# Attention beside mixture of experts on Trainium2: projections, their copies and TensorE's tiles of sums at other steps

## The chip, the cores and the metric

The kernel runs on one core of one Trainium2 chip. The metric is the device time of one execution in microseconds (us). TensorE (PE) multiplies matrices, VectorE (DVE), ScalarE (ACT) and GpSimd (POOL) work on tiles, SyncE (SP) issues most of the DMAs. Each engine runs its own list of instructions in order; they wait for each other by semaphores.

## The reference

One layer on x of shape (1, 256, 64, 64): 4096 positions of 256 channels. An attention with 8 heads of 32 channels, its residual, then a mixture of 8 experts of which each position takes 2, and its residual.

```python
xf = layernorm_over_channels(x).reshape(b, c, hw)          # 256 x 4096
q, k, v = split(w_qkv @ xf)                                # 8 heads, d = 32
q, k = l2norm(q), l2norm(k)
attn = softmax(einsum('bhsd,bhtd->bhst', q, k) * temperature)   # 4096 x 4096 a head
out = w_proj @ einsum('bhst,bhtd->bhsd', attn, v)
x = x + out
t = tokens(x); n = layernorm(t)
h = silu(n @ w1[e]) * (n @ w3[e]); y = h @ w2[e]           # top 2 of 8 experts, gated
t = t + sum_of_two(gate * y)
```

## The kernel before

Phase A (lines 73 to 362) normalises x, makes q, k and v and lays them out; q and k are kept as a high and a low half of 16 bits each, so that the scores are a float16 product of 98 rows. Phase B (from line 365) is the attention. Phase C routes the positions and runs the experts, with weights and inputs in 16 bit halves too. The change touches phase B alone.

Phase B goes over 8 chunks of 512 queries (W = 512, NW = 8). Each chunk has two halves, f = 0 and f = 1, the first and the last four heads. A half has 32 steps (NT), one for each tile of 128 keys; so a chunk has 64 steps (STEPS). The first chunk is written out, the other seven are one loop body of 64 steps written out. In a step:

- TensorE makes the scores of four heads (line 443, 16 products of 32 keys by 512 queries) in two parts of two heads. It works ahead: at step i it makes the parts 2i+3 and 2i+4, that is the second part of step i+1 and the first of step i+2, after a wait for both exponentials of step i. Three sets of two PSUM banks hold them (SETS). At the step before the last of a chunk it takes the second of these parts after the values.
- ScalarE takes the exponential of each part (line 565, two a step) into one of four buffers (Pb, NP = 4). Before it writes the buffer of step i it waits until TensorE and VectorE are done with step i-4.
- TensorE multiplies the exponentials with V and adds them up over the 32 steps in a PSUM bank, 6 for f = 0 and 7 for f = 1 (`values`, line 452).
- VectorE adds the exponentials into a running sum of 128 x 2048 (line 622; a copy at the first step, line 619), for the denominators. For four steps of each half (PE_TILES = 13, 18, 23, 28) it doesn't: there TensorE multiplies the exponentials with ones into the other bank (line 459, inside `values`), and VectorE goes on to the next step. ScalarE waits for VectorE only where the step i-4 isn't one of these.

What is left of a half is done during the next one, at fixed steps of it (`leftovers`, and the same constants in the lists of ScalarE and VectorE): ScalarE copies the result of the half at step 1 (AT_TAKE, line 546); TensorE makes the total of VectorE's sums at 3 (AT_TOTAL, line 466); VectorE adds TensorE's own sums at 4 (line 587); TensorE turns the denominators at 5 (line 472), VectorE inverts them at 6 (line 591); TensorE turns the result at 8 (line 478) and VectorE multiplies both at 8 (line 599). ScalarE copies the sums that TensorE made in this half at step 29 (AT_SUMS, line 552); the values of the next half wait for that copy.

A chunk's result is projected during the first half of the next chunk (`project`, lines 490 and 492, with the residual of x added by products with the identity), in two parts after the values of TensorE's steps 9 and 11 (AT_PROJ). ScalarE copies each part to X1 after its exponentials of steps 10 and 12 (AT_X1, line 540). The second part waits for the first copy, since both use bank 7; the first tile of ones of a first half waits for the second copy, and that of a second half for the normalised result of the first. After the second part SyncE loads the residual of the next chunk. The last chunk's leftovers stand behind the loop.

All steps are fixed when the kernel is built; there is no planner. The functions below share the names above.

Of the kernel before, what the change touches and what calls it, by code (L numbers as in the profile page):

```python
# [15 lines left out]
NH, D = 8, 32  # L16
# [4 lines left out]
NT = S // P  # L21
# [343 lines left out]
def phase_b(nc, sb, sem, ps, x_v, ident, ones, sel, wpt, K8, V, QS, Q8, X1, st, mv, q_first):  # L365

    STEPS = 2 * NT
    HALVES = 2 * STEPS
    NP = 4
    AT_TAKE, AT_TOTAL, AT_ADD = 1, 3, 4  # L370
    AT_DEN, AT_INVERT, AT_TURN, AT_NORM = 5, 6, 8, 8
    AT_PROJ, AT_X1, AT_SUMS = (9, 11), (10, 12), 29
    PE_TILES = (13, 18, 23, 28)
    SETS = 3

    def summed(i):

        return sum(k % NT not in PE_TILES for k in range(i))

    VH = summed(NT)  # L380

    with ExitStack() as c:
        Pb = sb("Pb", [P, NP, HALF, W], F32, c)
# [8 lines left out]
        x_in, scored, expd, pv_done, v_sum, pesum_copied, totalled, den_added, den_ps, den_rec, att_copied, att_t, att_ready, proj_ps, x1_ready, stat = [  # L392
            sem(n, c) for n in ("xr_in", "scored", "expd", "pv_done", "v_sum", "pesum_copied", "totalled", "den_added", "den_ps", "den_rec", "att_copied", "att_t",
                                "att_ready", "proj_ps", "x1_ready", "stat")]

        def bank(f):
            return 6 + f

        def score_banks(h):
            return 2 * (h % HALVES % SETS)  # L400

        with nc.Block() as block:  # L402
# [27 lines left out]
            def _(pe):  # L430
# [16 lines left out]
                def values(n, i, first):  # L447
                    f, t = divmod(i, NT)
                    if t == 0 and not (first and f == 0):
                        pe.wait_ge(pesum_copied, 2 * n + f)  # L450
                    for j in range(HALF):
                        m = pe.matmul(ps[j * D:(j + 1) * D, bank(f)], V[:, t, (f * HALF + j) * D:(f * HALF + j + 1) * D], Pb[:, i % NP, j], start=t == 0, stop=t == NT - 1)  # L452
                    if t in PE_TILES:
                        if t == PE_TILES[0] and f:
                            pe.wait_ge(att_ready, TW * (2 * n + 1))
                        if t == PE_TILES[0] and not f and not first:
                            pe.wait_ge(x1_ready, 2 * n)
                        for j in range(HALF):
                            m = pe.matmul(ps[j * D:(j + 1) * D, bank(1 - f)], ones[:, 0:D], Pb[:, i % NP, j], start=t == PE_TILES[0], stop=t == PE_TILES[-1])  # L459
                    m.then_inc(pv_done, 1)  # L460

                def total(n, f):
# [73 lines left out]
            @block.scalar  # L536
            def _(s):
                def x1_copy(n, h):
                    s.wait_ge(proj_ps, 2 * n + h + 1)
                    s.activation(X1[:, bass.ds(n * TW + 2 * h, 2), :], ps[:, bank(1)].rearrange("p (a c) -> p a c", a=2), ACT.Copy).then_inc(x1_ready, 1)  # L540

                def take(n, f, first=False):
                    s.wait_ge(pv_done, (2 * n + f + 1) * NT)
                    if not first:
                        s.wait_ge(att_t, 2 * n + f)
                    s.activation(att[:], ps[:, bank(f)], ACT.Copy).then_inc(att_copied, 1)

                def take_sums(n, f, first=False):
                    s.wait_ge(pv_done, (2 * n + f) * NT + PE_TILES[-1] + 1)
                    if not first:  # L550
                        s.wait_ge(den_ps, 2 * n + f)
                    s.activation(pesums[:], ps[:, bank(1 - f)], ACT.Copy).then_inc(pesum_copied, 1)

                def chunk(n, first=False):
                    for i in range(STEPS):
                        f, t = divmod(i, NT)
                        if i >= NP or not first:

                            s.wait_ge(pv_done, n * STEPS + i - NP + 1)
                            if (i - NP) % NT not in PE_TILES:  # L560
                                s.wait_ge(v_sum, 2 * VH * n + (summed(i - NP + 1) if i >= NP else summed(i - NP + 1 + STEPS) - 2 * VH))
                        for a in range(2):
                            s.wait_ge(scored, n * HALVES + 2 * i + a + 1)
                            at = score_banks(2 * i + a)
                            s.activation(Pb[:, i % NP, 2 * a:2 * a + 2], ps[:, at:at + 2], ACT.Exp).then_inc(expd, 1)  # L565
                        if t == AT_TAKE and f:
                            take(n, 0, first)
                        if t == AT_TAKE and not f and not first:
                            take(n - 1, 1)
                        if t == AT_SUMS:  # L570
                            take_sums(n, f, first and not f)
                        if not f and t in AT_X1 and not first:
                            x1_copy(n - 1, AT_X1.index(t))

                chunk(0, first=True)
                with s.Fori(1, NW) as n:
                    chunk(n)
                take(NW - 1, 1)
                x1_copy(NW - 1, 0)
                x1_copy(NW - 1, 1)  # L580

            @block.vector
            def _(v):
                def add_totals(n, f):
                    v.wait_ge(totalled, 2 * n + f + 1)
                    v.wait_ge(pesum_copied, 2 * n + f + 1)
                    v.tensor_tensor(pesums[:], pesums[:], ps[:, bank(f)], ALU.add).then_inc(den_added, 1)
# [14 lines left out]
                def chunk(n, first=False):  # L602
                    for i in range(STEPS):
                        f, t = divmod(i, NT)
                        if not (first and f == 0):
                            pn, pf = (n, 0) if f else (n - 1, 1)
                            if t == AT_ADD:
                                add_totals(pn, pf)
                            if t == AT_INVERT:
                                invert(pn, pf)  # L610
                            if t == AT_NORM:
                                normalise(pn, pf, first)
                        if t in PE_TILES:
                            continue
                        v.wait_ge(expd, n * HALVES + 2 * i + 2)
                        if t == 0:
                            if not first:
                                v.wait_ge(den_ps, 2 * n + f - 1)
                            v.tensor_copy(sums[:, f], Pb[:, i % NP]).then_inc(v_sum, 1)
                        else:  # L620
                            v.wait_ge(v_sum, n * 2 * VH + summed(i))
                            v.tensor_tensor(sums[:, f], sums[:, f], Pb[:, i % NP], ALU.add).then_inc(v_sum, 1)  # L622
# [632 lines left out]
```

## Time and profile before

| | us |
|---|---|
| runs (3) | 2055.6, 2053.4, 2053.03 |
| median | 2053.4 |
| profiled execution | 2054.31 |
| its span, first to last instruction | 2052.5 |
| TensorE busy | 1793.5 (87%) |
| VectorE busy | 1566.5 (76%) |
| ScalarE busy | 1257.4 (61%) |
| first exponential of the attention | 202.22 |
| mean granted clock of TensorE | 0.932 of full speed |

The span is counted from the first to the last instruction of the program. Busy is the time in which at least one instruction of the engine ran; it is an average over phases with different limits. In a timeline each row is a run of like instructions: start, duration, engine, line, operation, output and inputs, shapes, how many; in brackets the time that the engine stood idle before them and what ended it. In a window, busy time of each engine is given with its count of instructions.

### The profile page before, as it was taken

The numbers are of one execution on the slowest core, as the hardware profiler recorded it, in microseconds if no ns is written. First come the engines' busy times: TensorE is split into PE (matmuls) and PEld (weight loads), VectorE is DVE, ScalarE is ACT, GpSimd is POOL, SyncE is SP. The second block draws the span as 40 slices with busy tenths as digits, with TensorE's granted clock in tenths as the row PEclk, the third lists the DMA queues.
The fourth block names the chain that finished last, engine by engine and source line by source line (L and its number), as shares of the span: only waits on it lengthen the run. The fifth ranks groups of instructions, "written<-read, shape, count | busy, mean of one in ns | idle before, by whom it ended". The sixth has DMA issues, their size and how long they took to land. (4 is left out here: it accounts for less than half of the span.)

```text
span 2052.5 us, 47507 instructions
## 1 busy us (share of the span) xinstructions
PE 1793.5 (87%) x17921; PEld 875.5 (43%) x17922; DVE 1566.5 (76%) x1629; ACT 1257.4 (61%) x1604; POOL 191.9 (9%) x203
## 2 busy tenths in 40 slices
PE   7985999998999999999999999980579999999963
PEld 3442333333333323333333333380446766767741
DVE  6665999898998998998998989976955544555544
ACT  2443998897997988988979979723522222222212
POOL 5001000000000000000000000000012333322321
PEclk9998999999999999999999999955579999999985
DMA  1222000000000000000000000083001111111135
GB/s 51 63 66 57 16 9 9 15 7 20 9 3 19 10 10 12 9 10 13 9 11 19 2 20 10 2 312 97 0 21 41 41 41 39 40 38 41 41 91 178
DMA packets 54851, 77.22 MB, mean 38 GB/s; under 512 B 9120, under 2 KB 39408, under 8 KB 54672
## 3 DMA queue, kind: packets, MB, share of 16 engines
q1 hardware_dynamic: 45120, 47.21, 7.7%
q0 software_dynamic: 9552, 27.54, 4.3%
q8 instruction: 124, 2.03, 0.4%
q14 instruction: 55, 0.45, 0.1%
HBM read 44.04 MB, written 17.69 MB: 30 GB/s over the span
## 5 line engine op out<-in xcount | busy, mean ns | idle before, releaser
L622 DVE TENSOR_TENSOR sums<-sums,Pb 128x2048 f32<-128x2048 f32 x432 | 989.3, 2290 | 74.9 <-ACT Pb L565 60.6
L565 ACT ACTIVATE Pb<-ps 128x1024 f32<-128x1024 f32 x1024 | 959.5, 1053 | 81.4 <-PE ps L443 50.0
L443 PE MATMUL ps<-Q,K 98*32 98x512 f16 x8216 | 542.4, 384 | 73.6 <-ACT Pb L565 55.9
L452 PE MATMUL ps<-Pb,V 128*32 128x512 f32 x4096 | 532.9, 596 | 0.0
L443 PEld LDWEIGHTS ps<-Q,K 98*32 98x32 f16 x8216 | 180.8, 96 | 567.5 <-ACT Pb L565 382.3
L1055 PE MATMUL ps<-WX,xt 128*128 x1704 | 272.4, 309 | 10.9 <-issue 9.0
L1110 ACT ACTIVATE hT<-ps 128x512 f16<-128x512 f32 (+1 forms) x142 | 61.9, 487 | 340.7 <-PE ps L1062 340.7
L1138 DVE TENSOR_TENSOR hT<-ps,hT 128x512 f16<-128x512 f32 (+1 forms) x142 | 72.6, 553 | 192.8 <-ACT hT L1110 192.8
L1055 PEld LDWEIGHTS ps<-WX,xt 128*128 128x128 f16 x1704 | 147.2, 97 | 132.1 <-issue 31.0
L452 PEld LDWEIGHTS ps<-Pb,V 128*32 128x32 f32 x4096 | 124.6, 112 | 105.9 <-issue 2.0
L1072 PE MATMUL ps<-W2X,hT 128*128 x1278 | 151.3, 273 | 1.2 <-ACT hT L1110 1.2
L1072 PEld LDWEIGHTS ps<-W2X,hT 128*128 128x128 f16 x1278 | 125.0, 98 | 15.3 <-issue 1.4
L735 POOL MEMSET W2X<- 128x2048 f32 x1 | 1.8, 1809 | 1144.6 <-POOLq L402 1144.6
L1022 POOL DMA_INDIRECT expert_out<-y,target x71 | 70.1, 987 | 308.4 <-DVE y L1144 308.4
L1132 DVE SCALAR_TENSOR_TENSOR hh<-ps,hscale,sg 128x512 f32<-128x512 f32 (+1 forms) x142 | 74.8, 568 | 18.1 <-ACT sg L1104 10.8
L1017 POOL DMA_INDIRECT xs<-normed,source x72 | 69.9, 971 | 147.4 <-SPq L1024 117.6
L994 PE MATMUL ps<-XH 128*128 128x72 f32 x128 | 36.1, 438 | 45.4 <-DVE XH L917 45.4
L1104 ACT ACTIVATE sg<-ps,unscale 128x512 f32<-128x512 f32 (+1 forms) x142 | 70.1, 555 | 8.6 <-PE ps L1055 8.6
L339 PE MATMUL ps<-xc,wq 128*128 128x512 f32 x128 | 62.8, 639 | 10.8 <-ACT qraw L276 10.8
L459 PE MATMUL ps<-Pb,ones 128*32 128x512 f32 x512 | 65.9, 592 | 0.0
L1210 PE MATMUL ps<-ident,fin 128*128 128x128 f32 x64 | 19.7, 433 | 48.1 <-ACT fo L1219 31.0
L1062 PE MATMUL ps<-ident,hh 128*128 128x128 f32 x426 | 58.1, 272 | 0.0
(210 smaller groups left out, 1297.5 us busy)
## 6 DMA issues: line engine op xcount, KB each, us to landing
WX<-in_w SPq DMA_DIRECT2D x16, 682.0 KB, 11.5
Y<-expert_out POOLq DMA_DIRECT2D x16, 512.0 KB, 5.7
K<-kl SPq DMA_DIRECT2D x96, 64.0 KB, 2.0
Q<-X SPq DMA_DIRECT2D x192, 32.0 KB, 1.8
W2X<-in_w SPq DMA_DIRECT2D x8, 640.0 KB
xin<-in_x SPq DMA_DIRECT2D x8, 512.0 KB, 3.4
xres<-in_x SPq DMA_DIRECT2D x8, 512.0 KB, 3.5
normed<-XH SPq DMA_DIRECT2D x4, 1024.0 KB, 14.7
```

Source lines behind the costliest of these rows:

```text
L443: m = pe.matmul(ps[r * D:(r + 1) * D, score_banks(h) + b], K8[0:KR, f * HALF + j, t * P + r * D:t * P + (r + 1) * D], Q8[0:KR, f, j, :], s ...
L452: m = pe.matmul(ps[j * D:(j + 1) * D, bank(f)], V[:, t, (f * HALF + j) * D:(f * HALF + j + 1) * D], Pb[:, i % NP, j], start=t == 0, stop=t ...
L459: m = pe.matmul(ps[j * D:(j + 1) * D, bank(1 - f)], ones[:, 0:D], Pb[:, i % NP, j], start=t == PE_TILES[0], stop=t == PE_TILES[-1])
L565: s.activation(Pb[:, i % NP, 2 * a:2 * a + 2], ps[:, at:at + 2], ACT.Exp).then_inc(expd, 1)
L622: v.tensor_tensor(sums[:, f], sums[:, f], Pb[:, i % NP], ALU.add).then_inc(v_sum, 1)
L1017: g.indirect_dma_start(xs[:, i % 2], None, normed[:, :], bass.IndirectOffsetOnAxis(source[:, i:i + 1], 0)).then_inc(x_in[i % 2], 16)
L1022: g.indirect_dma_start(expert_out[:, :], bass.IndirectOffsetOnAxis(target[:, i:i + 1], 0), y[:, i % 2], None).then_inc(y_out[i % 2], 16)
L1055: m = pe.matmul(ps[:, bank + n, 0:b - a], xt[:, px, k], WS[:, bass.ds(2 * e + w, 1), pw, k, a:b].rearrange("p a h -> p (a h)"), start=i == ...
L1072: m = pe.matmul(ps[:, AY, 0:C], hT[:, px, k], W2S[:, bass.ds(2 * e + k // HK, 1), pw, k % HK, :].rearrange("p a c -> p (a c)"), start=n == ...
L1104: m = s.activation(sg[:, a:b], ps[:, A1 + n, 0:b - a], ACT.Silu, scale=unscale[:])
L1132: v.scalar_tensor_tensor(hh[:, a:b], ps[:, A3 + n, 0:b - a], hscale[:], sg[:, a:b], ALU.mult, ALU.mult).then_inc(h_r, 1)
L1138: v.tensor_tensor(hT[:, LO, a:b], ps[:, AT + n, 0:(b - a) * P].rearrange("p (k m) -> p k m", k=b - a), hT[:, HI, a:b], ALU.subtract).then_ ...
```

## The change

Four constants get other values, and the tiles that TensorE sums are now listed for each half on its own:

- the projections come after steps 9 and 12 of TensorE (9 and 11 before), their copies after steps 11 and 14 of ScalarE (10 and 12 before);
- the copy of TensorE's sums comes after step 30 (29 before);
- TensorE's tiles of sums are 16, 20, 24, 28 in the first half and 10, 16, 22, 28 in the second (13, 18, 23, 28 in both before). There are four in each half as before.

The waits that depend on these tiles follow the new lists. No instruction is added or dropped.

```diff
--- before.py
+++ after.py
@@ -369,13 +369,14 @@
     NP = 4
     AT_TAKE, AT_TOTAL, AT_ADD = 1, 3, 4
     AT_DEN, AT_INVERT, AT_TURN, AT_NORM = 5, 6, 8, 8
-    AT_PROJ, AT_X1, AT_SUMS = (9, 11), (10, 12), 29
-    PE_TILES = (13, 18, 23, 28)
+    AT_PROJ, AT_X1, AT_SUMS = (9, 12), (11, 14), 30
+
+    PE_TILES = ((16, 20, 24, 28), (10, 16, 22, 28))
     SETS = 3
 
     def summed(i):
 
-        return sum(k % NT not in PE_TILES for k in range(i))
+        return sum(k % NT not in PE_TILES[k // NT] for k in range(i))
 
     VH = summed(NT)
 
@@ -450,13 +451,14 @@
                         pe.wait_ge(pesum_copied, 2 * n + f)
                     for j in range(HALF):
                         m = pe.matmul(ps[j * D:(j + 1) * D, bank(f)], V[:, t, (f * HALF + j) * D:(f * HALF + j + 1) * D], Pb[:, i % NP, j], start=t == 0, stop=t == NT - 1)
-                    if t in PE_TILES:
-                        if t == PE_TILES[0] and f:
+                    mine = PE_TILES[f]
+                    if t in mine:
+                        if t == mine[0] and f:
                             pe.wait_ge(att_ready, TW * (2 * n + 1))
-                        if t == PE_TILES[0] and not f and not first:
+                        if t == mine[0] and not f and not first:
                             pe.wait_ge(x1_ready, 2 * n)
                         for j in range(HALF):
-                            m = pe.matmul(ps[j * D:(j + 1) * D, bank(1 - f)], ones[:, 0:D], Pb[:, i % NP, j], start=t == PE_TILES[0], stop=t == PE_TILES[-1])
+                            m = pe.matmul(ps[j * D:(j + 1) * D, bank(1 - f)], ones[:, 0:D], Pb[:, i % NP, j], start=t == mine[0], stop=t == mine[-1])
                     m.then_inc(pv_done, 1)
 
                 def total(n, f):
@@ -546,7 +548,7 @@
                     s.activation(att[:], ps[:, bank(f)], ACT.Copy).then_inc(att_copied, 1)
 
                 def take_sums(n, f, first=False):
-                    s.wait_ge(pv_done, (2 * n + f) * NT + PE_TILES[-1] + 1)
+                    s.wait_ge(pv_done, (2 * n + f) * NT + PE_TILES[f][-1] + 1)
                     if not first:
                         s.wait_ge(den_ps, 2 * n + f)
                     s.activation(pesums[:], ps[:, bank(1 - f)], ACT.Copy).then_inc(pesum_copied, 1)
@@ -557,7 +559,7 @@
                         if i >= NP or not first:
 
                             s.wait_ge(pv_done, n * STEPS + i - NP + 1)
-                            if (i - NP) % NT not in PE_TILES:
+                            if (i - NP) % NT not in PE_TILES[(i - NP) % STEPS // NT]:
                                 s.wait_ge(v_sum, 2 * VH * n + (summed(i - NP + 1) if i >= NP else summed(i - NP + 1 + STEPS) - 2 * VH))
                         for a in range(2):
                             s.wait_ge(scored, n * HALVES + 2 * i + a + 1)
@@ -610,7 +612,7 @@
                                 invert(pn, pf)
                             if t == AT_NORM:
                                 normalise(pn, pf, first)
-                        if t in PE_TILES:
+                        if t in PE_TILES[f]:
                             continue
                         v.wait_ge(expd, n * HALVES + 2 * i + 2)
                         if t == 0:
```

## Rows read from the trace of the kernel before

**Rows 1.** The page: busy us, share of the span and instructions of each engine.
```profile
PE 1793.5 (87%) x17921; PEld 875.5 (43%) x17922; DVE 1566.5 (76%) x1629; ACT 1257.4 (61%) x1604; POOL 191.9 (9%) x203
```

**Rows 2.** Windows over the first and second half of chunk 4; columns as named.
```profile
core 0: us, PE busy (x) PEld busy (x) DVE busy (x) ACT busy (x) POOL busy (x), PEclk, DMA share, GB/s
759.48:831.98 72.50, 67.52 (x828) 25.89 (x828) 61.66 (x34) 61.64 (x68) 0.00 (x0) 1.00 0.05 13
831.98:900.76 68.78, 66.04 (x848) 22.01 (x844) 67.00 (x36) 60.87 (x68) 0.00 (x0) 1.00 0.04 10
```

**Rows 3.** Timeline of ScalarE in the first half of chunk 4 (start, us, instructions).
```profile
781.53 1.03 ACT L565 ACTIVATE Pb<-ps 128x1024 f32<-128x1024 f32 x1 [0.39 <-PE ps L443]
785.73 0.60 ACT L540 ACTIVATE X<-ps 128x512 f32 x1 [3.17 <-PE ps L492]
786.23 3.77 ACT L565 ACTIVATE Pb<-ps 128x1024 f32<-128x1024 f32 x4
793.08 0.60 ACT L540 ACTIVATE X<-ps 128x512 f32 x1 [3.08 <-PE ps L492]
...
798.81 9.27 ACT L565 ACTIVATE Pb<-ps 128x1024 f32<-128x1024 f32 x10 [0.55 <-PE ps L443]
808.63 9.27 ACT L565 ACTIVATE Pb<-ps 128x1024 f32<-128x1024 f32 x10 [0.55 <-PE ps L443]
818.46 8.36 ACT L565 ACTIVATE Pb<-ps 128x1024 f32<-128x1024 f32 x9 [0.55 <-PE ps L443]
827.87 0.60 ACT L552 ACTIVATE pesums<-ps 128x512 f32<-128x512 f32 x1 [1.06 <-PE ps L459]
```

**Rows 4.** Timeline of TensorE around the second projection of that half.
```profile
785.52 1.05 PE L443 MATMUL ps<-Q,K 98*32 98x512 f16 x16
...
788.22 1.05 PE L443 MATMUL ps<-Q,K 98*32 98x512 f16 x16 [0.79 <-ACT Pb L565]
...
790.05 1.13 PE L490 MATMUL ps<-wpt,O 128*128 128x256 f32 x4
...
792.87 1.05 PE L443 MATMUL ps<-Q,K 98*32 98x512 f16 x16
...
798.15 1.04 PE L443 MATMUL ps<-Q,K 98*32 98x512 f16 x16
```

**Rows 5.** Timeline of VectorE in the same stretch.
```profile
781.85 11.59 DVE L622 TENSOR_TENSOR sums<-sums,Pb 128x2048 f32<-128x2048 f32 x5
797.46 2.29 DVE L622 TENSOR_TENSOR sums<-sums,Pb 128x2048 f32<-128x2048 f32 x1 [4.02 <-ACT Pb L565]
```

**Rows 6.** Timeline of ScalarE, second half of chunk 4 and into chunk 5.
```profile
858.85 1.94 ACT L565 ACTIVATE Pb<-ps 128x1024 f32<-128x1024 f32 x2 [0.33 <-DVE sums L622]
...
865.83 8.36 ACT L565 ACTIVATE Pb<-ps 128x1024 f32<-128x1024 f32 x9 [0.39 <-DVE sums L622]
...
893.99 0.60 ACT L552 ACTIVATE pesums<-ps 128x512 f32<-128x512 f32 x1 [1.06 <-PE ps L459]
...
900.76 2.95 ACT L565 ACTIVATE Pb<-ps 128x1024 f32<-128x1024 f32 x3 [2.51 <-PE ps L452]
```

**Rows 7.** Timeline of VectorE in the same stretch.
```profile
854.13 41.83 DVE L622 TENSOR_TENSOR sums<-sums,Pb 128x2048 f32<-128x2048 f32 x18
896.54 4.62 DVE L622 TENSOR_TENSOR sums<-sums,Pb 128x2048 f32<-128x2048 f32 x2 [0.57 <-ACT Pb L565]
902.82 1.23 DVE L619 COPY sums<-Pb 128x2048 f32<-128x2048 f32 x1 [1.67 <-ACT Pb L565]
```

**Rows 8.** Timelines of ScalarE and VectorE in chunk 0, and ScalarE's start of chunk 1.
```profile
225.89 1.94 ACT L565 ACTIVATE Pb<-ps 128x1024 f32<-128x1024 f32 x2 [0.29 <-DVE sums L622]
...
235.47 8.36 ACT L565 ACTIVATE Pb<-ps 128x1024 f32<-128x1024 f32 x9 [0.46 <-issue]
...
334.90 2.85 ACT L565 ACTIVATE Pb<-ps 128x1024 f32<-128x1024 f32 x3 [0.18 <-PE ps L443]
...
209.14 62.19 DVE L622 TENSOR_TENSOR sums<-sums,Pb 128x2048 f32<-128x2048 f32 x26 [0.48 <-ACT Pb L565]
```

**Rows 9.** Timeline of TensorE behind the last step of the attention.
```profile
1326.46 1.06 PE L466 MATMUL ps<-sums,ones 128*32 128x512 f32 x8 [1.00 <-DVE sums L622]
```

## The prediction

> **What bounds the kernel now.** I read the page's busy shares first, then the windows, then each engine's timeline. The page has TensorE busy 87%, VectorE 76%, ScalarE 61% of the span [rows 1], which names no bound, because it mixes the attention with the routing and experts behind it. The attention runs from 202 us to 1326 us, 16 halves of 32 steps (8 chunks, two halves each). Cut at the first exponential of each half, a first half takes 72.5 us and a second half 68.8 us [rows 2]; in both every engine is busy for 61 to 68 us, so all three run close together and what counts is who stands still when. ScalarE's exponentials come 0.905 us apart when nothing stops them (10 take 9.27 us, 9 take 8.36 [rows 3]; a difference of 0.91), 1.81 us a step, 58 us a half. The rest of a half is stalls of ScalarE, and they are of four kinds.
>
> (a) Copies of the projections, first half only: ScalarE finishes step 10, waits 3.17 us for TensorE's projection, copies from 785.73 and goes on at 786.23; the same after step 12, at 793.08, with 3.08 us [rows 3]. Seven first halves have both, 14 such waits. (b) A tile of sums on TensorE: 0.55 us of visible wait two steps later (808.63 [rows 3]); from 798.81 to there, ten exponentials, pass 9.82 us instead of 9.05, so a tile costs 0.77 us. (c) The copy of TensorE's sums at step 29: 1.06 us, in both halves [rows 3, 6]. (d) VectorE, second half only: four waits of 0.33 to 0.39 us before steps 13 to 16, the first and the last of them at 858.85 and 865.83 [rows 6]. VectorE then adds 18 tiles without a pause in 41.83 us, 2.32 us each [rows 7], against 1.81 us of ScalarE's step: it falls back 0.5 us a step, and with four buffers of exponentials ScalarE has to wait for it until a tile is TensorE's.
>
> TensorE's step takes 1.83 us (788.22 to the projection at 790.05), a projection 2.82 us (790.05 to 792.87) [rows 4].
>
> **Part 1, first half: projections after steps 9 and 12, copies after 11 and 14.** No instruction is added; none of those moved issues a DMA, and SyncE's load of the next residual, which waits for the second projection, comes a step later with tens of us to spare. ScalarE has the scores for one more exponential in hand when TensorE turns to the projection (it had them before too: the four exponentials after the copy run without a wait). In the new order that exponential runs ahead of the copy. With the times of [rows 3, 4]: second exponential of step 10 at 781.53, first of 11 at 782.44. The second of 11 needs the scores that TensorE starts at 785.52; they reach ScalarE 0.66 us later (798.15 to 798.81), so 786.18. The copy follows at 787.09 and holds ScalarE 0.50 us (785.73 to 786.23), so step 12 starts at 787.59. Before it started at 788.04 (786.23 and one step of 1.81): 0.45 us won. TensorE goes on at 787.35 instead of 788.22, where it stood 0.79 us waiting for step 11's exponential. Then step 12 at 787.59, 13 at 789.40; TensorE starts step 12 when ScalarE is through with it, 789.55, and the second projection at 791.38, next scores 2.82 us after, 794.20. First exponential of 14 at 791.21, second at 794.86 (794.20 + 0.66), copy, step 15 at 796.27. Before, step 15 came at 797.20 (793.08, 0.50 for the copy and two steps). Gain 0.9 us for both projections. It isn't the 6.2 us of the two waits, because TensorE's 2 x 2.82 us of projection stay and it has no slack: the wait moves from the copy to the exponential.
>
> **Part 2, first half: tiles 16, 20, 24, 28 instead of 13, 18, 23, 28.** Still four tiles of 0.77 us, so nothing on TensorE. VectorE now adds steps 8 to 15 in a row: from 781.85, five adds took 11.59 us and then it idled 4.02 us [rows 5]. Eight adds end at about 800.5, and step 19, which overwrites step 15's buffer, starts at about 804.3: 3.8 us to spare. Cost 0 as long as VectorE isn't 3.8 us later than here.
>
> **Part 3, second half: tiles 10, 16, 22, 28.** VectorE's run starts at 854.13, tied to the turned result of step 8, not to the tiles. It still does 17 adds before ScalarE's step 31 (up to tile 27), but tile 10 comes out before the waits. Adds of 8, 9, 11, 12, 13 end at 856.45, 858.78, 861.10, 863.43, 865.75. Step 12 starts at 856.57, grows by 0.7 us (tile 10 on TensorE), step 13 at 859.07, 14 at 860.88 (no wait, its buffer was tile 10's), 15 at 862.69, 16 at 864.50, 17 at 866.31. Before, 17 began at 865.83 + 1.81 = 867.64. Gain 1.3 us: the four waits and their remainders (about 2.1 us) less the visible 0.77 us of a tile that used to lie beside a wait. From 17 to 29 both orders have 12 steps and two tiles. The margin afterwards is nearly none: step 24 needs add 20, done 879.69, and starts at 879.78; step 30 needs add 26, done 891.31, and starts at 891.41. Bounds of this part: 0 (VectorE sets the pace all the way, as it does now) and 2.1 us (TensorE's tile costs nothing); I take 1.3, worked from the rows. The tile at step 10 waits until the other half's result is normalised, over at 854.13, and the tile comes about 2.5 us later: no wait.
>
> **Part 4, both halves: copy of the sums at 30 instead of 29.** The tile's delay of TensorE stays (0.77 us), but one exponential goes ahead of it, and when the copy's turn comes the sums are there. In [rows 3] nine exponentials from 818.46 end the steps before 30, so step 30 can start at 826.60 instead of 828.37 (827.87 + 0.50). Its second exponential, late by the tile's 0.77, starts at 828.28, the copy at 829.18, step 31 at 829.68 instead of 830.18. Gain 0.5 us a half. Bounds 0 and 1.06, the wait; 0.5 since TensorE's 0.77 us of tile can't be hidden.
>
> **Where the gain is carried on.** At the end of the second half VectorE is the later one: its pause of 0.57 us before the last two adds goes, nothing more [rows 7]. So ScalarE gains 1.8 us there and VectorE 0.6. That difference is swallowed at the turn of the loop, where ScalarE stops 2.5 us and VectorE idles 1.67 us before the next copy [rows 6, 7]; 1.67 less 1.2 leaves 0.4, so ScalarE's gain stands. In the last second half it does not: TensorE's total of the sums waits for the last add [rows 9], so 0.6 there. The turn's stop is put down to TensorE's last product; that one follows the last exponential and moves with it. From chunk 0 to 1, which has no turn, ScalarE waits 0.18 us only [rows 8].
>
> The Trainium skill (Runtime: NRT & Kernel Launch, on the small instruction memory) says that a taken branch breaks the sequential fetch and forces a fetch before execution goes on. That the turn costs 2.5 us and the passage without one 0.18 agrees. By it the stop is a fixed price; if VectorE's adds set it instead, 7.4 us of the sum would go, the second rival.
>
> **Chunk 0** differs. With nothing to normalise in its first half, VectorE adds 26 tiles in a row, 2.40 us each (62.19 us), and ScalarE waits for it from step 12 (225.89) to 16 (235.47) [rows 8]. The first tile now comes at 16, so VectorE's pace lasts three steps longer: 3 x 0.59 = 1.8 us lost there, 0.5 won at the copy. Its second half wins the 1.3 us back, as VectorE's adds, which never stop, end where they did. I take 0 for the chunk; bounds -1.5 and +1.5.
>
> **Sum.** First halves of chunks 1 to 7: 7 x (0.9 + 0.5) = 9.8. Second halves of chunks 1 to 6: 6 x (1.3 + 0.5) = 10.8. Last second half 0.6. Chunk 0: 0. Together 21.2 us. The profiled execution took 2054.31 us with a span of 2052.5, 0.9 above the median of 2053.4. 2054.3 - 21.2 = 2033.1, by the median 2032.2.
>
> **Rivals.**
> 1. VectorE still paces the second half. For: margins of 0.1 us at steps 24 and 30, and the 2.40 us of chunk 0, at which add 26 ends 1.2 us later. Against: 18 adds of 2.32 us in a later chunk. Price 6 x 1.2 = 7.2: 2039.4.
> 2. The turn of the loop ends by VectorE's work. Six turns pass on 0.6 instead of 1.8: 7.4 less, 2039.6. Against: VectorE's last add ends at 901.16, after ScalarE started at 900.76.
> 3. The copies are worth nothing where they are: if the exponential doesn't get ahead of the wait, step 11's two and the copy follow 786.18 in a row and step 12 starts at 788.49, 0.45 us later than now. 7 x 0.9 lost and 14 x 0.45 on top: 12.6, so 2044.8. Against: the four exponentials from 786.23 that run without a wait.
> 4. Slower: VectorE's adds lengthen because there is no pause left for them. Place: the second halves and chunk 0. With 17 adds in seven second halves and 56 in chunk 0 the gain is used up when an add comes every 2.47 us instead of 2.32; at 2.50 the loss is 7 x 17 x 0.18 + 56 x 0.10 = 27 against 21.2, so 2058. Against: no row has an add over 2.40 us apart. First halves keep their 3.8 us.
>
> **How the numbers follow.** Forecast 0.70 (2028 to 2037), rival 1 0.12, rival 2 0.04, rival 3 0.07, rival 4 0.03, and 0.04 for something smaller or larger of no name. The range 2025.5 to 2042 takes in the forecast, rivals 1 and 2, the bounds of chunk 0 and of part 3. A difference of 0.2% is 4.1 us, about what can be told from no change. Faster 0.91, same 0.05, slower 0.04.
>
> **What would show it.** First half of chunk 4 at 71.1 us and second half at 67.0. The waits of the 14 copies in the loop gone, and in their place about 2.8 us before the second exponentials of steps 11 and 14, released by the scores. The wait for the sums' copy gone. In the second half no wait of ScalarE for VectorE, and VectorE without a pause from step 8 to the end. VectorE's 4.02 us pause in the first half smaller. The turn of the loop still 2.5 us. Chunk 0's first half over a us longer. I am wrong if second halves stay above 68 us (part 3), first halves above 72 (part 1), or if VectorE's adds come more than 2.35 us apart.

## The result, and the profile after

The changed kernel takes 2031.4 us in the median of 4 runs (2030.2 to 2033.1), beside 2054.5 us of the kernel before in its 4 runs (2053.0 to 2058.6): a ratio of 0.9885, 95% interval 0.9868 to 0.9902, so 1.0 to 1.3% faster. The forecast was 2032.2. The profiled execution took 2030.63 us with a span of 2028.8.

The page hardly tells the two apart. Its row of busy times after:

```profile
PE 1787.3 (88%) x17921; PEld 874.8 (43%) x17922; DVE 1566.7 (77%) x1629; ACT 1255.6 (62%) x1604; POOL 191.9 (9%) x203
```

The same instructions: beside [rows 1] TensorE's busy time is 6.2 us less and the others' differ by under 2 us, while the span is 23.7 us shorter. A stall that goes leaves no mark in a busy time. The windows over the halves of chunk 4 show it, columns as in [rows 2]:

```profile
748.79:820.04 71.25, 67.48 (x828) 25.84 (x828) 64.06 (x34) 61.65 (x69) 0.00 (x0) 1.00 0.05 14
820.04:886.52 66.48, 65.56 (x844) 21.94 (x844) 64.82 (x36) 60.52 (x68) 0.00 (x0) 1.00 0.04 10
```

71.25 and 66.48 us against 72.50 and 68.78 (the forecast had 71.1 and 67.0). The timeline of ScalarE through this chunk (start, duration, what, how many, idle time before and its releaser; line numbers are one or two higher than before), beside [rows 3, 6]:

```profile
771.00 1.94 ACT L567 ACTIVATE Pb<-ps 128x1024 f32<-128x1024 f32 x2 [0.40 <-PE ps L444]
775.65 1.03 ACT L567 ACTIVATE Pb<-ps 128x1024 f32<-128x1024 f32 x1 [2.71 <-PE ps L444]
776.57 0.59 ACT L542 ACTIVATE X<-ps 128x512 f32 x1
777.04 4.70 ACT L567 ACTIVATE Pb<-ps 128x1024 f32<-128x1024 f32 x5
784.36 1.03 ACT L567 ACTIVATE Pb<-ps 128x1024 f32<-128x1024 f32 x1 [2.62 <-PE ps L444]
785.29 0.59 ACT L542 ACTIVATE X<-ps 128x512 f32 x1
785.76 6.53 ACT L567 ACTIVATE Pb<-ps 128x1024 f32<-128x1024 f32 x7
...
846.22 11.11 ACT L567 ACTIVATE Pb<-ps 128x1024 f32<-128x1024 f32 x12 [0.57 <-PE ps L444]
...
881.20 1.03 ACT L567 ACTIVATE Pb<-ps 128x1024 f32<-128x1024 f32 x1 [0.56 <-PE ps L444]
882.12 0.59 ACT L554 ACTIVATE pesums<-ps 128x512 f32<-128x512 f32 x1
882.60 1.95 ACT L567 ACTIVATE Pb<-ps 128x1024 f32<-128x1024 f32 x2
886.52 1.94 ACT L567 ACTIVATE Pb<-ps 128x1024 f32<-128x1024 f32 x2 [1.97 <-PE ps L444]
```

The copies (L542, L554) have no wait in front of them any more. In the first half the wait for the projection stands before an exponential now, 2.71 and 2.62 us. In the second half the waits for VectorE are gone. The stops left are all for TensorE: 0.55 to 0.57 us behind each of its tiles, and 0.40 to 0.80 us behind its products for the other half's leftovers, which were there before as well. Only the last row was not foreseen: the stop at the turn of the loop (where the loop's body ends and the queue branches back) is 1.97 us, not 2.5.

VectorE in the same chunk, beside [rows 5, 7]:

```profile
771.31 13.91 DVE L624 TENSOR_TENSOR sums<-sums,Pb 128x2048 f32<-128x2048 f32 x6
785.51 4.62 DVE L624 TENSOR_TENSOR sums<-sums,Pb 128x2048 f32<-128x2048 f32 x2 [0.29 <-ACT Pb L567]
791.50 2.29 DVE L624 TENSOR_TENSOR sums<-sums,Pb 128x2048 f32<-128x2048 f32 x1 [1.36 <-ACT Pb L567]
...
842.18 46.48 DVE L624 TENSOR_TENSOR sums<-sums,Pb 128x2048 f32<-128x2048 f32 x20
888.59 1.23 DVE L621 COPY sums<-Pb 128x2048 f32<-128x2048 f32 x1
```

The pause of 4.02 us is down to 0.29 and 1.36, and in the second half VectorE adds 20 tiles to the end at the old pace (46.48/20 = 2.32 us) and goes straight into the next chunk. Behind the last step TensorE's total starts at 1302.46 instead of 1326.46 [rows 9], so the attention ends 24.0 us earlier:

```profile
1302.46 1.10 PE L468 MATMUL ps<-sums,ones 128*32 128x512 f32 x8 [2.21 <-DVE sums L624]
```

### The profile page after: what moved, and what is told of

It reads as the page before. It is cut to its first block and busy times, and to the rows that moved or that the text cites. A ratio compares the mean times of both kernels' runs of the same rounds, so it can differ in the third digit from the quotient of the medians.

```text
span 2028.8 us, 47507 instructions
## 1 busy us (share of the span) xinstructions
PE 1787.3 (88%) x17921; PEld 874.8 (43%) x17922; DVE 1566.7 (77%) x1629; ACT 1255.6 (62%) x1604; POOL 191.9 (9%) x203
## 5 line engine op out<-in xcount | busy, mean ns | idle before, releaser
L1112 ACT ACTIVATE hT<-ps 128x512 f16<-128x512 f32 (+1 forms) x142 | 61.9, 487 | 340.4 <-PE ps L1064 340.4
```

## The experiments

Except for e11 and e12, each run below is a single execution. They are read by their halves, cut at the exponentials: from chunk 2 on the first two lengths of the table repeat within 0.1 us inside a kernel. Whole times are a rougher measure. They also hold the moment at which the attention starts (202.2 to 204.1 us, 206.9 in the trace of e12) and the first four steps after each turn of the loop, and in e4 these two together make 7 us against the profile of the kernel before; more of that below. "To step 31" is from the first exponential of a second half to that of its step 31; "from step 4" is from step 4 of a first half to its end. These cuts leave the turn of the loop out. Medians over chunks 2 to 7:

| | first half from step 4 | second half to step 31 | last exponential to the next chunk's first | whole time, single or median, us |
|---|---|---|---|---|
| before | 64.5 | 64.3 | 3.6 | 2054.5 |
| after | 63.1 | 62.6 | 3.0 | 2031.4 |
| e1, sums copied at 29 | 63.5 | 63.1 | 3.7 | 2044.4 |
| e2, sums copied at 31 | 63.0 | 62.1 | 3.9 | 2032.2 |
| e3, tiles of the second half | 64.4 | 63.1 | 3.8 | 2048.5 |
| e4, tiles of the first half | 64.4 | 64.3 | 3.7 | 2061.6 |
| e5, projections and copies | 63.7 | 64.3 | 3.7 | 2050.1 |
| e6, copies alone, a step later | 62.5 | 64.3 | 3.7 | 2042.6 |
| e7, three tiles in first halves | 62.4 | 62.5 | 2.3 | 2026.6 |
| e8, chunk 0's tiles early | 63.1 | 62.5 | 3.1 | 2030.3 |
| e9, chunks written out | 64.4 | 63.2 | 0.9 | 2023.5 |
| e10, chunk 0's waits swapped | 63.1 | 62.5 | 3.0 | 2028.9 |
| e11, combined | 61.9 | 62.6 | 2.2 | 2020.8 |
| e12, combined, written out | 62.0 | 62.5 | 0.9 | 2004.6 |

The kernel before ran at 2052.9 beside e1 to e4, 2058.1 beside e5 to e8, and at 2055.3 in the median of 7 beside e9 to e12.

**Each part alone.** e3, e4 and e5 put one part of the change into the kernel before.

```diff
-    PE_TILES = (13, 18, 23, 28)
+    PE_TILES = ((13, 18, 23, 28), (10, 16, 22, 28))        # e3
+    PE_TILES = ((16, 20, 24, 28), (13, 18, 23, 28))        # e4
-    AT_PROJ, AT_X1, AT_SUMS = (9, 11), (10, 12), 29
+    AT_PROJ, AT_X1, AT_SUMS = (9, 12), (11, 14), 29        # e5
+    AT_PROJ, AT_X1, AT_SUMS = (9, 11), (11, 13), 29        # e6
```

> The kernel before with the tiles of the second halves alone at 10, 16, 22, 28. Forecast's part 3: ScalarE's waits for VectorE before steps 13 to 16 are gone in chunks 1 to 7, a second half is 1.3 us shorter up to step 31, six of them count and VectorE's end hides the last one: about 8 us, 2046. Rival (VectorE paces the half wherever its tiles lie): waits for VectorE come at other steps, no gain.

> The kernel before with the tiles of the first halves alone at 16, 20, 24, 28. Forecast's part 2: nothing in chunks 1 to 7 (VectorE has 3.8 us to spare), chunk 0's first half about 1.8 us longer, of which its second half wins part back. 2054.5 to 2056. Rival (VectorE gets late in the first halves of all chunks): waits for VectorE at steps 16 to 19, more than 4 us in all.

> The kernel before with the projections after steps 9 and 12 and their copies after 11 and 14 alone. Forecast's part 1: the two waits of 3.1 us before the copies go, one of 2.8 us before the second exponential of steps 11 and 14 takes the place of each, 0.9 us gained in seven first halves: 6.3 us, 2048. Rival (the exponential doesn't get ahead of the wait): first halves 0.9 us longer than before.

> The kernel before with the projections where they were (9 and 11) and only the copies one step later, after 11 and 13. Worked with the same rows as the forecast: step 11's second exponential at 786.18, the copy behind it, TensorE's step 11 at 787.35, its second projection at 789.2, next scores at 792.0, second exponential of step 13 at 792.7, step 14 at 794.1 against 795.4. Gain 1.3 us a first half, 9 us in all, more than with the second projection a step later (0.9), because TensorE doesn't stand waiting at all. Rival (the second projection waits for the first copy, ended about 787.7, and TensorE stalls): gain 0.5 or less.

e3: 64.3 to 63.1 us, 1.24 less, with no wait for VectorE in the looped chunks: part 3 as forecast (1.3), and the rival by which VectorE paces the half is out. Its whole time is 4.4 us below that of the kernel before beside it, where I expected about 8: against the profile of before, the attention starts 1.9 us later and the first four steps of chunks 1 to 7 take 2.8 us more. The kernel before has 28 of them there; the row of its list of waits (us in total, times, longest), chunks 1 to 7:

```profile
ACT Pb L565 <- DVE sums L622: 10.4, 28, 0.4
```

e4: nothing in the looped chunks (64.4 against 64.5) and 2.1 us more in chunk 0's first half (65.5 to 67.7), of which 1.7 from step 4 on, as forecast (1.8). Its whole time, 2061.6, is 8.7 above the kernel before beside it, though. The windows tell where it went; first those of chunks 3, 4 and 5 from the first exponential to that of step 4, then three short ones inside chunk 3's:

```profile
621.67:631.75 10.08, 8.09 (x72) 2.50 (x72) 6.16 (x4) 8.26 (x10) 0.00 (x0) 0.66 0.13 31
765.27:775.23 9.96, 7.96 (x72) 2.44 (x72) 5.89 (x4) 8.18 (x9) 0.00 (x0) 0.66 0.13 32
908.36:916.20 7.84, 5.42 (x72) 1.74 (x72) 5.51 (x4) 7.84 (x10) 0.00 (x0) 1.00 0.17 40
...
623.50:625.50 2.00, 1.84 (x20) 0.79 (x24) 1.23 (x1) 1.88 (x3) 0.00 (x0) 0.50 0.19 45
625.50:627.50 2.00, 2.00 (x20) 0.36 (x16) 1.59 (x1) 1.68 (x3) 0.00 (x0) 0.50 0.20 49
627.50:629.50 2.00, 2.00 (x20) 0.66 (x16) 0.89 (x2) 1.33 (x2) 0.00 (x0) 0.50 0.07 16
```

Same work, 10 us or 7.8, by the granted clock of TensorE: 0.66 of full speed in the mean, 0.50 (1.2 GHz) through the 6 us of the last three rows, against 1.00 (2.4 GHz). TensorE had stood idle 2.59 us at the turn of the loop just before. Some turns are followed by such a stretch and some are not, in the kernel before too (8.72 us with a clock of 0.80 in chunk 5, 8.01 with 1.00 in chunk 4). The seven chunks together spend 5.1 us more on it in this run than in the profile of before; another 1.9 us were lost before the attention began. I put neither down to the edit: e3 and e5, with other edits, have such a stretch in chunk 4 too (10.2 and 10.1 us with a clock of 0.66). Chunk 1, which no turn precedes, has 7.7 to 7.8 us and a clock of 1.00 in every run.

e5: 64.5 to 63.7 us, 0.8 less (forecast 0.9), the waits before the copies replaced by 2.7 and 2.6 us before the exponentials. e6 wins 1.9, where I expected 1.3. ScalarE's timeline of e6 and TensorE's, chunk 4:

```profile
782.01 1.03 ACT L567 ACTIVATE Pb<-ps 128x1024 f32<-128x1024 f32 x1 [2.72 <-PE ps L444]
782.93 0.59 ACT L542 ACTIVATE X<-ps 128x512 f32 x1
783.40 2.86 ACT L567 ACTIVATE Pb<-ps 128x1024 f32<-128x1024 f32 x3
788.41 1.03 ACT L567 ACTIVATE Pb<-ps 128x1024 f32<-128x1024 f32 x1 [2.14 <-PE ps L444]
```

```profile
781.34 1.05 PE L444 MATMUL ps<-Q,K 98*32 98x512 f16 x16
...
783.09 1.05 PE L444 MATMUL ps<-Q,K 98*32 98x512 f16 x16
...
784.93 1.13 PE L492 MATMUL ps<-wpt,O 128*128 128x256 f32 x4
...
787.74 1.05 PE L444 MATMUL ps<-Q,K 98*32 98x512 f16 x16
```

TensorE runs through from one projection to the other without a wait (before, 0.79 us at 788.22 [rows 4]; in e5, 0.41). So of the change's first part only the later copies are worth anything; moving the second projection a step later as well costs 1.1 us a first half, with the tiles where they were. Of that, 0.48 us are the longer wait (2.62 us at step 14 in e5, 2.14 at step 13 in e6), and 0.68 us are a stop at the second exponential of step 15, behind the tile of step 13, which e5 has and e6 hasn't. My sum for e6 stopped at step 14 and left this out; it covers 1.3 of the 1.9.

**The copy of the sums, and what the turn of the loop costs.** e1 and e2 are the changed kernel with one constant.

```diff
-    AT_PROJ, AT_X1, AT_SUMS = (9, 12), (11, 14), 30
+    AT_PROJ, AT_X1, AT_SUMS = (9, 12), (11, 14), 29        # e1
+    AT_PROJ, AT_X1, AT_SUMS = (9, 12), (11, 14), 31        # e2
```

> The changed kernel with one constant back: the copy of TensorE's sums after step 29 again. Theory A (the stop of ScalarE at the turn of the loop runs from the last thing that it waits for, the scores of the last exponential, and lasts about 3.6 us from there, whatever the engine does meanwhile): the copy's wait of 1.06 us is back in every half, a half is 0.5 us longer up to step 31, and the stop at the turn goes from about 2.0 us back to 2.5 or more, so a second half costs 1.1 us more. Sum 8 x 0.5 + 6 x 1.1 + 0.3 = about 10.9, so 2042. Rival B (the stop got shorter through the tiles or the projections, not through the copy): the stop stays at 2.0, sum 7.3, so 2039.

> The changed kernel with the copy of TensorE's sums after step 31, behind the last exponential of a half. Theory A: the copy lies in the stop at the turn, from the arrival of the last exponential's scores to the next exponential stays 3.6 us, so the next chunk starts 0.5 us earlier, six times: about 3 us, 2028.5. First halves unchanged. Rival B (a stop of fixed length behind the last instruction): no gain, 2031.4, or a little slower.

e1: the halves are 0.4 and 0.5 us longer and the time from the last exponential to the next is 3.5 to 4.2 us again (3.0 after); 2044.4. Theory A is borne out, theory B not (the whole time was expected at 2042 by A, 2039 by B). The trace has the instructions of ScalarE's queue too. At the turn into chunk 5 the branch and the first instruction behind it (engine, op, count, duration, first and last start), first before, then after, then e7:

```profile
L576 ACTq COMPARE_BRANCH  x1: 45/45/45, 897.5 to 897.5; - x1
L576 ACTq FUSED_REGOPS  x1: 50/50/50, 900.6 to 900.6; - x1
```

```profile
L578 ACTq COMPARE_BRANCH  x1: 45/45/45, 883.3 to 883.3; - x1
L578 ACTq FUSED_REGOPS  x1: 50/50/50, 886.3 to 886.3; - x1
```

```profile
L582 ACTq COMPARE_BRANCH  x1: 45/45/45, 883.3 to 883.3; - x1
L582 ACTq FUSED_REGOPS  x1: 50/50/50, 885.9 to 885.9; - x1
```

From the branch to what follows it 3.1 us, 3.0 and 2.6. The queue runs ahead of the engine: it is at the branch shortly after the last wait is through, that for the scores of the last exponential. Before, that exponential starts at 897.2, 0.3 us ahead of the branch, and only the rest of it covers the branch. After, the engine is busy with the copy of the sums (882.12) and two exponentials, the branch comes 0.2 us before the last of them starts, and 0.5 us more of it lies beside work. The mean over the six turns is 3.17 us from the branch on before and 3.03 after, so of the 3.8 us that the turns win in all, 3.0 are the earlier branch and 0.8 a cheaper one; why it was cheaper is open.

VectorE branches back in the same loop, and its queue is at the next instruction 0.31 to 0.35 us later in every run. Its body has 188 instructions in the trace, ScalarE's 393. So the 3 us are a price of ScalarE's list here, not of every branch.

e2: no gain, where theory A as I put it promised 3 us; the time alone would fit rival B. The trace has a slip in the deduction, not in the theory: the scores of the last exponential don't come earlier (TensorE makes them after step 30's exponential), so neither does the branch, which comes 0.4 us behind the start of the last exponential (885.45 against 885.03 into chunk 5) and 3.1 to 3.4 us ahead of what follows it. Up to step 31 a second half is 0.5 us shorter, and that is lost again waiting; the time from the last exponential on is 3.9 us with the copy in it. Of the three steps tried, 30 is the place for the copy.

**Where the work is tight.** e7 and e8 are the changed kernel with the tiles kept apart for chunk 0 (the waits counted accordingly).

```diff
-    PE_TILES = ((16, 20, 24, 28), (10, 16, 22, 28))
+    PE_TILES = ((16, 22, 28), (10, 16, 22, 28))            # e7
+    FIRST_TILES = ((16, 20, 24, 28), (10, 16, 22, 28))     # e7, chunk 0
+    FIRST_TILES = ((10, 16, 22, 28), (10, 16, 22, 28))     # e8, chunk 0; PE_TILES as after
```

> The changed kernel with three tiles of TensorE's (16, 22, 28) in the first halves of chunks 1 to 7, four in chunk 0. VectorE does one add more (2.3 us), of about 4.8 us that it now idles behind step 16. If TensorE and ScalarE set the first half: 0.77 us shorter each, 5.4 us in all, 2026. If VectorE becomes the bound: waits for it at steps 19 to 27 or 31 and no gain.

> The changed kernel with chunk 0's first half at 10, 16, 22, 28 instead of 16, 20, 24, 28. The forecast has 1.8 us lost in chunk 0's first half because its first tile comes late. Theory: the first half is shorter by 1 to 2 us, but VectorE never stops in chunk 0, so little of it is left at the end of its second half: 0 to 1.5 us. Rival (ScalarE carries it on in full): 1.8 us.

e7: 63.1 to 62.4 us from step 4, the 0.7 of a tile, and VectorE takes the add more without anyone waiting for it:

```profile
792.50 2.29 DVE L628 TENSOR_TENSOR sums<-sums,Pb 128x2048 f32<-128x2048 f32 x1 [1.36 <-ACT Pb L571]
795.00 27.94 DVE L628 TENSOR_TENSOR sums<-sums,Pb 128x2048 f32<-128x2048 f32 x12 [0.21 <-ACT Pb L571]
```

The turns are shorter too, 2.3 us instead of 3.0 although nothing was moved there: the branch comes 0.5 us before the last exponential instead of 0.2, and it is 2.4 to 2.6 us from its landing in all six. What made the branch cheaper is open (ScalarE's body has 394 instructions in the trace instead of 393; e11 has that too, and 2.4 to 2.6 us). In the whole time this second gain doesn't show: the seven halves win 4.7 us, which is all that 2026.6 is below 2031.4, and the 4.7 us of the turns are spent again, 3.8 in the four steps after them (9.9 and 10.5 us in two chunks with a clock of 0.83 and 0.84) and 1.3 before the attention began.

e8: chunk 0's first half 64.4 us instead of 66.9, its second half 66.8 instead of 65.1; 0.8 us in all. VectorE, which never rests in chunk 0, takes back most of it, as the theory had it.

**Written out, and the order of two waits.**

```diff
                 chunk(0, first=True)
-                with v.Fori(1, NW) as n:
+                for n in range(1, NW):                      # e9, on TensorE and ScalarE too
                     chunk(n)
```

```diff
-                        v.wait_ge(expd, n * HALVES + 2 * i + 2)
                         ...
                             v.wait_ge(v_sum, n * 2 * VH + summed(i))
+                            v.wait_ge(expd, n * HALVES + 2 * i + 2)    # e10, in chunk 0
```

> The changed kernel with the seven looped chunks written out on TensorE, ScalarE and VectorE, so that no engine branches back; nothing else moves. If the stop at the turn is the price of the branch (2.6 to 3.3 us from the branch to what follows it): ScalarE's stop of 2.0 us goes, six times, 12 us. VectorE's adds then all have constants in their waits as in chunk 0, where they come 2.40 us apart instead of 2.33: if that goes with the constants and not with the first pass, the second halves lose some 1.2 us each again, 7 us. Together about 2026; 2019 if the pace stays at 2.33. If the stop has another cause (a wait for TensorE's last product), no gain.

> The changed kernel with the order of VectorE's two waits swapped in chunk 0 alone: first for the exponentials' count, then for its own last add, as the looped chunks have it on the chip. Theory: the 0.10 us between two adds in chunk 0 (0.03 in the others) come from the wait for its own add standing as an instruction of its own, so adds come 2.33 us apart there too and chunk 0 is 2 to 4 us shorter: 2028 to 2029. Rival (it is the first pass through the code): no change, 2031.

e9: the 3.0 us from the last exponential to the next are 0.9, an exponential's own distance, at each of the turns, so the stop was the branch's. Each of chunks 1 to 7 has 7.8 us from its first exponential to step 4; TensorE stands idle there for at most 0.3 us at a time and the slow stretches are gone. Against that, VectorE's adds come 2.40 us apart in every chunk (45.41 us for 19), as the forecast's first rival had them, and ScalarE waits for it again:

```profile
840.32 45.41 DVE L624 TENSOR_TENSOR sums<-sums,Pb 128x2048 f32<-128x2048 f32 x19
...
844.15 10.20 ACT L567 ACTIVATE Pb<-ps 128x1024 f32<-128x1024 f32 x11 [0.45 <-PE ps L444]
854.66 2.18 ACT L567 ACTIVATE Pb<-ps 128x1024 f32<-128x1024 f32 x2 [0.31 <-DVE sums L624]
857.05 5.61 ACT L567 ACTIVATE Pb<-ps 128x1024 f32<-128x1024 f32 x6 [0.21 <-DVE sums L624]
```

A second half is 0.6 us longer for it (I had 1.2) and a first half 1.3 (I had none there): VectorE has no rest at a turn to catch up in, and ScalarE waits for it at steps 10 and 11 already (0.46 us each). The turn alone isn't the cause: e12 below has no turn either, but adds at 2.32 us, and its chunks 1 to 7 have no wait for VectorE.

e10 shows that the pace goes with the form of the wait, not with the first pass through the code. (Its expectation names the two waits in the order that the trace has them in; in the source the order is the reverse.) VectorE's timeline in chunk 0, after, then e10:

```profile
209.38 57.45 DVE L624 TENSOR_TENSOR sums<-sums,Pb 128x2048 f32<-128x2048 f32 x24 [0.69 <-ACT Pb L567]
```

```profile
212.59 51.15 DVE L627 TENSOR_TENSOR sums<-sums,Pb 128x2048 f32<-128x2048 f32 x22 [0.39 <-ACT Pb L567]
```

57.45/24 = 2.39 us an add against 51.15/22 = 2.33. An add waits for two things, the exponentials and the add before it. In chunk 0 the second wait stood as an instruction of the queue between two adds, and VectorE idled 0.10 us before each; with the order swapped (and in the loop) that one is carried by the add itself, the wait for the exponentials goes through while the add before it runs, and 0.03 us are left. Chunk 0 is 0.8 us shorter although its first four steps took 1.3 us more at a lower clock (0.59 against 0.69); its second half alone is 0.7 shorter. 2028.9 us.

**Put together.** e11 has the projections after 9 and 11 with copies after 11 and 13, three tiles in the looped first halves, e8's tiles and e10's waits; e12 is e11 written out, with the waits swapped everywhere.

> What the runs found put together: projections after 9 and 11 with copies after 11 and 13 (1.1 us a first half better than with the second projection at 12), three tiles 16, 22, 28 in the looped first halves, chunk 0's first half at 10, 16, 22, 28, sums copied at 30, chunk 0's waits swapped. From the changed kernel: 8 + 5.4 + 1 + 2.5 less what VectorE no longer gives (its work is about 134 of then 135 us a chunk): 2016, 2013 to 2021. If VectorE becomes the bound, waits for it show up in the first halves.

> The combined kernel with all chunks written out and VectorE's waits swapped everywhere. The turns' stops go (6 x 1.3 to 2.0 us); VectorE's work of about 134 us a chunk then sets the end: about 1 to 1.5 us a chunk, 2006 to 2010. If the pace of adds went back to 2.40: 2014 and no gain.

e11: 2020.8 us in the median of 4, ratio 0.9842 to the kernel before (0.9813 to 0.9870), at the upper end of what I expected; its runs lie between 2012.7 and 2026.8, wider than any other here. Its one trace is of the 2012.7. A first half in it is 1.2 us shorter than in the changed kernel, where the expectation has 1.9: 0.7 is the tile, as in e7, but taking the second projection back to step 11 brings only 0.5 and not 1.1. The waits are those of e5 and e6 (2.14 us at step 13 for 2.62 at step 14), but what e6 saved besides, the stop behind the tile of step 13, isn't there to be saved when the first tile is at 16. The parts don't add up. Why the other three executions were slower wasn't seen.

e12: 2004.6 us (2000.3 to 2006.2), ratio 0.9746 (0.9728 to 0.9764): 2.5% faster than the kernel before, 1.3% below the time of the changed one, and 1.4 us below the range that I expected. The windows over its chunk 4, both halves:

```profile
737.86:807.59 69.73, 68.49 (x844) 26.11 (x844) 68.28 (x36) 61.47 (x70) 0.00 (x0) 1.00 0.05 15
807.59:871.94 64.35, 63.63 (x820) 21.38 (x820) 62.72 (x35) 60.39 (x68) 0.00 (x0) 1.00 0.03 8
```

TensorE is busy 98 to 99% of both halves, VectorE about 98%. I had expected VectorE to set the end, but ScalarE waits for it only in chunk 0, and in the other chunks for TensorE alone. So TensorE is the nearer bound now, with VectorE close behind; that less work for TensorE would bring more is argued, not tried.

## Why the prediction was right, point by point, and where it was not

By the cuts at the exponentials, where the 24.0 us are, beside the terms of the sum:

| | forecast | measured |
|---|---|---|
| first halves of chunks 1 to 7 | 9.8 | 8.6 |
| second halves of chunks 1 to 6, to step 31 | 10.8 | 10.5 |
| turns behind them | 0 | 3.8 |
| last second half | 0.6 | 0.55 |
| chunk 0 | 0 | 0.67 |
| together | 21.2 | 24.0 |

That the time came within 0.8 us of the forecast is in part luck. The traces have 24.0 us of gain and the medians 23.1, against 21.2; the fourth run of the kernel before put its median 1.1 us above the one that the forecast started from, and the first halves' shortfall hides part of what the turns brought.

*Part 1* (0.9 us a first half): right in mechanism and size. The second exponential of step 11 had 2.71 us of wait, of step 14 2.62; I had about 2.8. e5 alone gives 0.8. Worked from the second exponential of step 10, step 15 starts 14.76 us later in the trace of after, 14.74 in the forecast. What the forecast did not see is that the move of the second projection takes away more than half of what the later copies bring with the old tiles (e6: 1.9).

*Part 2* (cost 0, chunk 0 apart): right from chunk 2 on, by e4 and by the absence of waits for VectorE in these first halves. Of the 3.8 us to spare 3.6 were there (in chunk 4 the adds of steps 8 to 15 end at 790.13, and step 19 starts at 793.77), and e7 could load VectorE further.

*Part 3* (1.3 us): right. e3 has 1.24; VectorE's adds run on 46.48 us without a pause and the next step never waits, on the margin of 0.1 us. Rival 1 would have needed the pace of chunk 0, and e9 shows what that does (0.6 us a second half, where the rival had 1.2).

*Part 4* (0.5 us a half): right within a half (e1: 0.4 and 0.5). *The step that failed is the carrying over*: "the turn of the loop still 2.5 us". The stop of ScalarE went from 2.4 to 2.8 us down to 2.0, for the most part because moving the copy put work behind the last wait, beside which the branch runs (3.0 of the 3.8 us; the other 0.8 are the branch itself, 3.03 us instead of 3.17, with an open cause). I had taken the stop as a fixed price behind the last instruction; it is a price from the branch on, and the branch is reached ahead of the engine. With 3.8 us it is the largest error of the sum.

*First halves* came out 1.2 us short: from step 4 on chunks 2 to 7 have 1.4 us less each, exactly the term, but chunk 1 only 0.5, since VectorE came into it late from chunk 0, a cost that the forecast left at nothing: ScalarE waits 0.29 us for it before step 10, and 3.26 us instead of 2.71 for TensorE at step 11. With faster adds in chunk 0 (e10) that first half is 63.4 us instead of 64.1. The rest, 0.2 us, is in the first four steps after the turns.

*Chunk 0*: first half 66.9 us instead of 65.5, 1.4 longer (I had 1.8 less 0.5); the second half 65.1 instead of 67.2, 2.1 shorter (I had 1.3). That leaves 0.67 us of gain where I had none, inside the bounds of 1.5.

*Rival 2* (VectorE ends the turn) is out: into chunk 5 ScalarE starts at 886.52, 2.1 us before VectorE's last add of chunk 4 ends (842.18 and 46.48). *Rival 3* is out by the first three rows of ScalarE's timeline after: the exponential goes ahead of the copy. *Rival 4* did not come: 2.32 us an add, without pauses too. (Its price has a slip: 27 us lost against 21.2 won is 2059, not 2058.)

Without the branch the stop is gone (e9, 0.9 us from the last exponential to the next instead of 3.0). The forecast took it as a price of fixed length at a fixed place; the traces have 2.4 to 3.8 us for it, counted from the branch. The Trainium skill (Runtime: NRT & Kernel Launch, Instruction fetch mechanics) says that a taken branch forces a fetch before execution goes on when its target is not in the engine's current two pages of instructions (the forecast left this condition out). The stop behind ScalarE's branch and the 0.31 to 0.35 us behind VectorE's, whose body is half as long, agree with that; no run here shows the fetch itself.

## What to carry to other kernels

When two engines feed each other through a short buffer, put a copy that waits for a long matmul one unit of work later than its data, so that the buffered unit runs first; but leave the matmul where it is unless a run of its own shows a gain. Where a loop's branch back is dear, let the last thing that the engine's queue has to wait for come as early as it can, with work behind it, since the price starts at the branch. Before you let an engine end one phase late, look whether the next gives it time to catch up: behind a turn it cost nothing here, from chunk 0 to chunk 1, without a turn, 0.9 us. And try parts together that touch the same stretch: two that won 0.7 and 1.1 us alone won 1.2 in one kernel.

## What the runs showed of the hardware that I had not expected

- From ScalarE's taken branch to the next instruction of its queue it takes 3.0 to 3.1 us in all six turns of the changed kernel, 3.0 to 3.4 in the kernel before, up to 3.8 (e5), and 2.4 to 2.6 with one instruction more in the body (e7, e11). The time starts when the queue reaches the branch, not when the engine is done. VectorE's branch in the same loops takes 0.31 to 0.35 us.
- After TensorE's 2.5 us of idleness at a turn, its granted clock is at times at the lower level (0.50, 1.2 GHz, for some 6 us of 10 in e4) and at times not; in e4 a chunk costs up to 2.3 us more by that. Written out, chunks 1 to 7 have no turn and no such stretch left (e9, e12).
- Two waits of one VectorE instruction aren't alike: with the wait for the engine's own last result as an instruction of its own the gap is 0.10 us, with it on the instruction 0.03. Over 26 adds in a row that is 1.8 us.
